# A recommendation tower on one core: one-hot tiles issued a step ahead of their lookups, products in runs of three tiles in the last block, and the last z block and three dense layers in two halves of the batch

**Profiler page.** How to read it: one execution, slowest core, us unless ns; L and a number is a source line. 1 busy time by engine, 2 the same in 40 slices (tenths; PEclk the granted TensorE clock), 3 DMA queues, 4 the chain that set the end, 5 groups by cost and what they waited for, 6 DMA issues and landing times.

```text
span 219.5 us, 3186 instructions
## 1 busy us (share of the span) xinstructions
PE 194.5 (89%) x1276; PEld 60.4 (28%) x1276; DVE 143.3 (65%) x140; ACT 41.8 (19%) x55; POOL 135.1 (62%) x202
## 2 busy tenths in 40 slices
PE   2599956568489999999998999999989999899895
PEld 1244512111122222232323232323322232222341
DVE  3599924743506889899967658899964566455310
ACT  3977820000020002001111021101011121101323
POOL 7998988898988888888888888600022222204000
PEclk9999996676758999999999999999999999999999
DMA  5999900000000000000000000000000000000000
GB/s 151 290 323 410 330 12 15 9 12 9 12 15 12 10 12 17 13 12 10 15 12 12 13 14 11 12 3 1 1 1 3 0 0 0 0 3 1 0 0 0
DMA packets 6682, 9.75 MB, mean 44 GB/s; under 512 B 1974, under 2 KB 4470, under 8 KB 6667
## 3 DMA queue, kind: packets, MB, share of 16 engines
q1 hardware_dynamic: 3722, 8.03, 11.2%
q0 software_dynamic: 2944, 1.51, 3.8%
HBM read 9.53 MB, written 0.00 MB: 43 GB/s over the span
## 4 chain that ended last, share of the span: by engine, by line
PE 87%; DVE 5%; ACT 4%; issue 3%; POOL 1%; DVEq 0%; POOLq 0%
PE ps L554 32%; PE ps L567 23%; PE ps L578 9%; PE ps L521 9%; PE ps L516 5%; PE ps L591 3%; DVE prod L475 3%; PE ps L532 2%; PE ps L502 2%; PE ps L586 2%; DVE hot L460 1%; ACT lower L403 1%; ACT ids_half L398 1%; PE ps L597 1%; ACT eT L412 1%
## 5 line engine op out<-in xcount | busy, mean ns | idle before, releaser
L475 DVE TENSOR_TENSOR prod<-ps,eT 128x1024 f32<-128x1024 f32 (+1 forms) x100 | 110.9, 1165 | 56.2 <-PE ps L554 46.3
L370 POOL DMA_INDIRECT gathered<-tbl,ids_sb x92 | 92.9, 1010 | 15.3 <-issue 15.0
L554 PE MATMUL ps<-eT,w_sb 32*128 32x512 f32 (+2 forms) x380 | 76.3, 663 | 2.6 <-ACT eT L413 1.5
L567 PE MATMUL ps<-prod,sel 128*32 128x512 f32 x380 | 53.5, 619 | 0.0
L384 POOL TENSOR_TENSOR tabs<-tabs 128x512 f32<-128x512 f32 x8 | 10.1, 1268 | 52.1 <-ACT tabs L433 52.1
L554 PEld LDWEIGHTS ps<-eT,w_sb 32*128 32x128 f32 (+2 forms) x380 | 23.9, 189 | 53.9 <-issue 34.4
L460 DVE TENSOR_SCALAR hot<-ids_half,row_of 125x2048 bf16<-125x2048 f16 x34 | 28.3, 899 | 4.1 <-ACT ids_half L398 4.1
L377 POOL MEMSET pause<- 128x256 f32 x91 | 30.3, 333 | 0.1
L516 PE MATMUL ps<-hot,tabs 125*32 125x512 bf16 x136 | 16.0, 456 | 12.5 <-DVE hot L460 10.3
L521 PE MATMUL ps<-hot,lower 125*32 125x512 bf16 x272 | 25.5, 455 | 0.0
L578 PE MATMUL ps<-z_sb,w_sb 128*128 128x512 f32 x40 | 20.3, 621 | 1.4 <-ACT eT L416 1.4
(11 more groups left out here) (30 smaller groups left out, 46.1 us busy)
## 6 DMA issues: line engine op xcount, KB each, us to landing
w_sb<-w SPq DMA_DIRECT2D x1, 1536.0 KB
gathered<-tbl,ids_sb POOLq DMA_INDIRECT x92, 2.3
tabs<-hot SPq DMA_DIRECT2D x3, 448.0 KB
w_sb<-wst SPq DMA_DIRECT2D x1, 640.0 KB, 13.1
w_sb<-wst SPq DMA_DIRECT2D x1, 576.0 KB, 11.9
tabs<-hot SPq DMA_DIRECT2D x1, 560.0 KB
w_sb<-wst SPq DMA_DIRECT2D x1, 512.0 KB, 10.4
w_sb<-w SPq DMA_DIRECT2D x1, 512.0 KB
```

Of the source, the lines that this page charges most:

```text
L370: pool.indirect_dma_start(gathered[J][:, b, K * r:K * r + K], None, tables[f], bass.IndirectOffsetOnAxis(ap=ids_sb[:, F * b + f:F * b + f ...
L475: dve.tensor_tensor(prod[:, p % XSLOTS, 0:n, :], ps[:, s:s + n, :], eT[:, I:I + 1, :].broadcast_to([P, n, B]), ALU.mult).then_inc(multipli ...
L554: mm = pe.matmul(ps[:, 2 * (p % TSLOTS) + i - first, :], w_sb[rows, w_tile(q), :], eT[rows, J, :], start=True, stop=True)
L567: mm = pe.matmul(z_ps[K * (u % G):K * (u % G) + K, :], sel[:, u // G, :], prod[:, p % XSLOTS, t - FIRST_TILE[p], :], start=(u < G), stop=( ...
```

**Old kernel.**

- time before, median of 3 runs: 221.22 us (219.29 to 221.88)
- profiled execution: 221.21 us, span 219.5 us
- PE busy: 194.5 us (89%)
- DVE busy: 143.3 us (65%)
- POOL busy: 135.1 us (62%)
- ACT busy: 41.8 us (19%)
- granted TensorE clock, mean: 0.946
- chain that ended last: PE 87%, DVE 5%, ACT 4%, issue 3%, POOL 1%

**Reference program.**

```python
e = jnp.stack([tbl_f[ids[:, f]] for f in range(39)], axis=1)        # 512 x 39 x 32
# for each pair (row, col), row < col:
z = jnp.einsum('bpc,apc,bpa->bp', e[:, ROW, :], w, e[:, COL, :])    # w: 32 x 741 x 32
h = jnp.concatenate([z, dense_ctx], axis=1)                         # 512 x 757
h = jnp.maximum(h @ W_top1 + b_top1, 0.0)                           # 512 x 512
h = jnp.maximum(h @ W_top2 + b_top2, 0.0)                           # 512 x 256
return h @ W_top3                                                   # 512 x 1
```

**Patch.** Three things. "hot" steps are put in the list apart from "look" steps; VectorE makes one-hot tiles at "hot", TensorE uses them at "look", and each "hot" stands at least one step ahead of the "look" that needs it. There are still six one-hot buffers. In the last block (three fields) a product of VectorE takes three tiles, in two groups of three PSUM banks; the other blocks stay at two tiles. The last z block's copy, its part of layer one, and layers two and three are each done as two halves of 256 samples, with banks of their own.

```diff
+HALVES = [slice(0, B // 2), slice(B // 2, B)]
...
-PAIRS = [(q, i, min(2, QUADS[q][2] - i)) for q in range(NQUAD) for i in range(0, QUADS[q][2], 2)]
...
-TSLOTS = 3
-XSLOTS = 6
+TBANKS = 6
+XTILES = 12
+RUNS, RUN_BANK, RUN_SLOT = [], [], []
+for _q in range(NQUAD):
+    _n = 2 if FIELDS_IN[QUADS[_q][0]] == G else 3
+    for _i in range(0, QUADS[_q][2], _n):
+        _k = sum(FIELDS_IN[QUADS[_run[0]][0]] == FIELDS_IN[QUADS[_q][0]] for _run in RUNS)
+        RUNS.append((_q, _i, min(_n, QUADS[_q][2] - _i)))
+        RUN_BANK.append(_n * (_k % (TBANKS // _n)))
+        RUN_SLOT.append(_n * (_k % (XTILES // _n)))
...
+def run_ahead(p, at):
+    return max([i + 1 for i in range(p) if at[i] < at[p] + RUNS[p][2] and at[p] < at[i] + RUNS[i][2]], default=0)
...
-    steps += [("ids", 0), ("lower", 0), ("ids", 1), ("look", 0, 0, 3), ("lower", 1), ("ids", 2), ("look", 0, 3, 8),
-              ("keep", 0), ("lower", 2), ("ids", 3), ("look", 1, 0, 8), ("lower", 3), ("keep", 1), ("look", 2, 0, 8),
-              ("keep", 2), ("quad", 0), ("look", 3, 0, 2), ("quad", 1), ("look", 3, 2, 5), ("quad", 2),
-              ("look", 3, 5, 8), ("quad", 3), ("look", 3, 8, 10), ("keep", 4), ("keep", 3)]
+    steps += [("ids", 0), ("lower", 0), ("ids", 1), ("hot", 0, 0, 8), ("look", 0, 0, 3), ("lower", 1), ("ids", 2),
+              ("look", 0, 3, 8), ("keep", 0), ("lower", 2), ("ids", 3), ("hot", 1, 0, 8), ("look", 1, 0, 8),
+              ("lower", 3), ("keep", 1), ("hot", 2, 0, 8), ("look", 2, 0, 8), ("keep", 2), ("hot", 3, 0, 4),
+              ("quad", 0), ("look", 3, 0, 2), ("hot", 3, 4, 6), ("quad", 1), ("look", 3, 2, 4), ("hot", 3, 6, 8),
+              ("quad", 2), ("look", 3, 4, 6), ("hot", 3, 8, 10), ("quad", 3), ("look", 3, 6, 10), ("keep", 4),
+              ("keep", 3)]
...
-        h1_ps = [ps[:, bank, :] for bank in (1, 5, 2, 3)]
-        h2_ps = [ps[:, bank, :] for bank in (0, 4)]
-        y_ps = z_ps[0:1, :]
+        h1_ps = [[ps[:, bank, of] for bank in banks] for of, banks in zip(HALVES, [(1, 5, 2, 3), (0, 4, 7, 6)])]
+        h2_ps = [[ps[:, bank, of] for bank in banks] for of, banks in zip(HALVES, [(1, 5), (2, 3)])]
+        y_ps = [ps[0:1, bank, of] for of, bank in zip(HALVES, (0, 4))]
...
             for step in PLAN:
-                if step[0] == "look":
+                if step[0] == "hot":
...
                         dve.wait_ge(t_made, p + 1)
...
-                        if p >= XSLOTS:
-                            dve.wait_ge(summed, SUMS_THROUGH[p - XSLOTS])
-                        s = 2 * (p % TSLOTS)
-                        dve.tensor_tensor(prod[:, p % XSLOTS, 0:n, :], ps[:, s:s + n, :],
+                        if run_ahead(p, RUN_SLOT):
+                            dve.wait_ge(summed, SUMS_THROUGH[run_ahead(p, RUN_SLOT) - 1])
+                        s, x = RUN_BANK[p], RUN_SLOT[p]
+                        dve.tensor_tensor(prod[:, x:x + n, :], ps[:, s:s + n, :],
                                           eT[:, I:I + 1, :].broadcast_to([P, n, B]), ALU.mult).then_inc(multiplied, 1)
...
-                        if p >= TSLOTS:
-                            pe.wait_ge(multiplied, p - TSLOTS + 1)
+                        if run_ahead(p, RUN_BANK):
+                            pe.wait_ge(multiplied, run_ahead(p, RUN_BANK))
...
+            for i, of in enumerate(HALVES):
+                for m in range(M1):
+                    if m == 0:
+                        pe.wait_ge(z_kept, NZ + i)
...
+                    pe.matmul(h1_ps[i][m], w1_sb[:, NZ - 1, P * m:P * m + P], z_sb[:, NZ - 1, of],
+                              start=True, stop=True).then_inc(h1_made, 1)
+            for i, of in enumerate(HALVES):
+                for k in range(M1):
+                    pe.wait_ge(h1_kept, M1 * i + k + 1)
...
+                    for m in range(M2):
+                        mm = pe.matmul(h2_ps[i][m], w2_sb[:, k, P * m:P * m + P], h1_sb[k][:, of],
+                                       start=(k == 0), stop=(k == M1 - 1))
...
+            for i, of in enumerate(HALVES):
+                for k in range(M2):
+                    pe.wait_ge(h2_kept, M2 * i + k + 1)
+                    mm = pe.matmul(y_ps[i], w3_sb[:, k:k + 1], h2_sb[k][:, of], start=(k == 0), stop=(k == M2 - 1))
+                mm.then_inc(y_made, 1)
```

More of the change, by code:

```diff
@@ L71 @@
 WTILES = W_BASE[NBLK]
-PAIRS = [(q, i, min(2, QUADS[q][2] - i)) for q in range(NQUAD) for i in range(0, QUADS[q][2], 2)]
[L75 to L78, removed]
-TSLOTS = 3
-XSLOTS = 6
+TBANKS = 6
[8 more added lines that the diff above has]
+        RUN_SLOT.append(_n * (_k % (XTILES // _n)))
+NRUN = len(RUNS)
+RUN_OF_TILE = [p for p, (_, _, n) in enumerate(RUNS) for _ in range(n)]
+FIRST_TILE = [TILE_BASE[q] + i for q, i, _ in RUNS]
+def run_ahead(p, at):
+    return max([i + 1 for i in range(p) if at[i] < at[p] + RUNS[p][2] and at[p] < at[i] + RUNS[i][2]], default=0)
 ZTILES = P // G
@@ L183 @@
 EARLY = [s[1:] for s in PLAN if s[0] == "early"]
-SUMS_THROUGH = [next(i + 1 for i, s in enumerate(SUMS) if s[1] + s[2] >= FIRST_TILE[p] + PAIRS[p][2])
-                for p in range(NPAIR)]
+SUMS_THROUGH = [next(i + 1 for i, s in enumerate(SUMS) if s[1] + s[2] >= FIRST_TILE[p] + RUNS[p][2])
+                for p in range(NRUN)]
 assert sorted(TURNS) == list(range(NBLK))
@@ L223, in dlrm_tower @@
         w_sb = sb("w_sb", [P, WTILES, P])
-        prod = sb("prod", [P, XSLOTS, 2, B])
+        prod = sb("prod", [P, XTILES, B])
         row_int = {n: sb(f"row_int{n}", [P, n], I32) for n in ROW_SETS}
@@ L248, in dlrm_tower @@
         h_early = [tabs[:, M1 * B * i:M1 * B * (i + 1)].rearrange("p (m b) -> p m b", m=M1) for i in range(2)]
[L250 to L253, removed]
+        h1_sum = [prod[:, m, :] for m in range(M1)]
+        h1_sb = [prod[:, M1 + m, :] for m in range(M1)]
+        h2_sb = [prod[:, 2 * M1 + m, :] for m in range(M2)]
+        y_sb = prod[0:1, 2 * M1 + M2, :]
         ps = ctx.enter_context(nc.psum_tensor("ps", [P, 8, B], F32))
@@ L345, in _ @@
                                          dense_t[2 * i:2 * i + 2, :]).then_inc(dense_in[step[1]], 16)
-            sp.wait_ge(y_kept, 1)
+            sp.wait_ge(y_kept, len(HALVES))
             sp.dma_start(y.rearrange("b o -> o b"), y_sb).then_inc(y_out, 16)
@@ L418, in _ @@
                     act.wait_ge(summed, step[2])
-                    act.activation(z_sb[:, step[1], :], z_ps, ACT.Copy).then_inc(z_kept, 1)
+                    if step[1] < NZ - 1:
+                        act.activation(z_sb[:, step[1], :], z_ps, ACT.Copy).then_inc(z_kept, 1)
+                    else:
+                        for of in HALVES:
+                            act.activation(z_sb[:, step[1], of], z_ps[:, of], ACT.Copy).then_inc(z_kept, 1)
                 elif step[0] == "early":
@@ L433, in _ @@
                         act.activation(h_early[1][:, m, :], side_ps, ACT.Copy).then_inc(early_kept, 1)
[L434 to L441, removed]
+            for i, of in enumerate(HALVES):
+                for m in range(M1):
+                    act.wait_ge(h1_added, M1 * i + m + 1)
+                    act.activation(h1_sb[m][:, of], h1_sum[m][:, of], ACT.Relu).then_inc(h1_kept, 1)
+            for i, of in enumerate(HALVES):
+                for m in range(M2):
+                    act.wait_ge(h2_made, M2 * i + m + 1)
+                    act.activation(h2_sb[m][:, of], h2_ps[i][m], ACT.Relu, bias=b2_sb[:, m:m + 1]).then_inc(h2_kept, 1)
+            for i, of in enumerate(HALVES):
+                act.wait_ge(y_made, i + 1)
+                act.activation(y_sb[:, of], y_ps[i], ACT.Copy).then_inc(y_kept, 1)
         @block.vector
@@ L464, in _ @@
                     J, I, _ = QUADS[q]
-                    for p in range(NPAIR):
-                        if PAIRS[p][0] != q:
+                    for p in range(NRUN):
+                        if RUNS[p][0] != q:
                             continue
-                        n = PAIRS[p][2]
+                        n = RUNS[p][2]
                         dve.wait_ge(t_made, p + 1)
@@ L471, in _ @@
                             dve.wait_ge(eT_made, turns(J))
-                        if p >= XSLOTS:
-                            dve.wait_ge(summed, SUMS_THROUGH[p - XSLOTS])
-                        s = 2 * (p % TSLOTS)
-                        dve.tensor_tensor(prod[:, p % XSLOTS, 0:n, :], ps[:, s:s + n, :],
+                        if run_ahead(p, RUN_SLOT):
+                            dve.wait_ge(summed, SUMS_THROUGH[run_ahead(p, RUN_SLOT) - 1])
+                        s, x = RUN_BANK[p], RUN_SLOT[p]
+                        dve.tensor_tensor(prod[:, x:x + n, :], ps[:, s:s + n, :],
                                           eT[:, I:I + 1, :].broadcast_to([P, n, B]), ALU.mult).then_inc(multiplied, 1)
[L477 to L483, removed]
+            for i, of in enumerate(HALVES):
+                for m in range(M1):
+                    dve.wait_ge(h1_made, M1 * i + m + 1)
```

(49 more changed lines are left out.)

**After the run.** New time over old: 0.9347, so faster.

The changed kernel takes 207.0 us (median of 4 runs, 205.13 to 209.4), the kernel before 221.55 us beside it (219.29 to 224.46). The ratio is 0.9347, with a 95% interval from 0.9226 to 0.9468. Ratios here compare undisturbed executions only, so they can differ a little from the ratio of two medians. The profiled execution took 206.8 us with a span of 205.1 us, 14.4 us under the span before.

What follows compares the result with a forecast made beforehand. TensorE and VectorE taking turns from 34 to 62 us carried the gain, capped by the gathers at 13 us; with 3 us from the last block and 0.5 from the halves, 16.5 us gave 204.7, predicted 205 us, range 201 to 211.

Steps and rivals of the forecast that it cites:

- The first stretch: 34 to 62 us, TensorE and VectorE alternating: tiles made a step ahead, with smaller gains up to 68 us, save 10 to 17 us.
- the turns and the clock: 34 to 62 us: ending the alternation gains 8 us at clock 0.68, about 13 at full clock.
- the limit at full clock: 34 to 62 us: at full clock TensorE needs 12.4 us, VectorE leads, and the gain is about 13 us.
- The cap by the gathers: Block 7's gathered rows, usable near 103 us and transposed at 116.97 before, let the front move up at most about 14 us.
- what is left behind the cap: Gain of the first stretch remaining after the gathers limit it at block 7: taken as 13 us.
- The three-tile runs: Last block: one product of three tiles with two bank groups saves 3 us of 27 us, TensorE being held by two-tile products.
- The halves: Last z copy and layers: a dropped wait and shorter copies, against twice as many weight loads, net 0.5 us.
- a wait for an activation: End of the kernel: splitting into 256 samples drops a 0.7 us wait for the activation of 0.69 us.
- twice as many weight loads: End of the kernel: 256-sample matmuls double the weight loads, costing about 0.7 us.
- The way to the other side: Weight loads hold 256-column matmuls, three-bank groups stall, one-hot waits only move: ends near 224 us; chance of slower 0.01.

**Why the prediction was right, and where its terms were off.**

The prediction was 205 us with a range from 201 to 211; measured were 207.0. The main cause is the order of the one-hot tiles. Before, VectorE made the tiles of the last table's lookup behind the products of the quad ahead, and those products waited for TensorE, so the two engines took turns between 29 and 62 us: TensorE waited 10.3 us for one-hot tiles and worked at a mean clock of 0.68. Issued a step ahead, the tiles are there when the lookup comes; those waits are gone, the clock is 1.00, and at the transpose of block 5 the kernel is 20.2 us ahead (65.16 us against 85.33). The order alone, put into the kernel before, gave 209.4 us against 219.5; the rest of the change with the old order back took 219.7 us beside 219.5 (ratio 0.982, with an interval from 0.969 to 0.995, as its runs scatter). By the ratios that is 4.7% and 1.8%, and 6.5% for the whole change.

The first stretch gives more than the prediction had, before any cap. It said 10 to 17 us, and the trace shows 17.2 at the first transpose and 20.2 at the second. Both parts were named, the turns and the clock, and the runs size them. When the old order was kept and TensorE's idle time filled with full-array matmuls, the clock stayed at 1.00 and the lead at block 5 was 8.6 us; by difference the remaining 11.6 us are turn-taking. The 8.6 us are those of one execution; over all its runs that filling gained 4.3 us by the medians (215.3 against 219.5, ratio 0.982), so the clock's part differs between executions.

The prediction took VectorE for the limit at full clock, with 13 us of work and 2 us of ends. Here TensorE set the pace: it waited for no one-hot tile and no product, and the four quads with the lookup ran from 31.26 to 42.5 us, 30.78 to 59.8 before. Part of this is that VectorE makes four of that lookup's ten one-hot tiles ahead of its first product, where it had idled 3.9 us.

The transposes that open the next stretch took 1.09 us at the low level of the clock and 0.63 at the high one. The Trainium skill, "TensorE: Matmul & The Clock Gate", section "What's actually happening", says that the gate is at half rate by default and that recent activity opens it. The two kernels agree: from 34 to 62 us TensorE was busy 18.3 of 28 us at 0.68 before, and 26.5 of 28 us at 1.00 after. Busy time alone does not give the clock, though: with the old order and small matmuls of 16 rows in the gaps it was busy 13.70 of 15 us at 0.67.

The cap by the gathers was right in kind, and block 7 was the block that set it. The prediction said that block 7 would be usable near 103 us and that the front could move up by at most 14 us there. TensorE in fact waits 3.37 us for it and starts at 104.38 us, a lead of 12.6. A wait of 2.45 us at block 6 was not forecast: the last gather of block 6 had left at 76.64 us before, and left at 78.92 after, while the transposes were by then 20 us ahead. Shown by experiment: with the pauses between gathers cut from 256 to 64 elements, the changed kernel took 198.9 us, 8.1 us less than 207.0, with no wait for gathered rows and a lead of 20.0 us kept through to block 9; the same cut in the kernel before gave nothing (221.3 us against 219.5, ratio 1.006 with an interval from 0.999 to 1.013).

The term that was mis-sized is what is left behind the cap. The prediction took 13 us, and it is 10.6. Two things make it so, of about the same size. The gathers came 2.3 us later: the last one of block 7 left at 101.98 us, 99.71 before, and the transpose started 2.4 us behind it; without that delay the lead at block 7 would have been 14.9 us, not 12.6. And the prediction missed that waiting for a gather also costs the clock. Behind the wait of 3.37 us TensorE runs at half rate for a while: four transposes took 1.12 us, 0.66 elsewhere, and the next two matmuls of layer one 3.53 us, 1.98 elsewhere. These are the 2.0 us between the leads at blocks 7 and 8. Behind the wait of 2.45 us it runs at half rate too, but that costs nothing in the end, as the time would have gone into the wait for block 7. Of the 9.6 us of lead lost from block 5 to block 8, 5.8 are waiting and 3.8 are the half clock behind the two waits.

The three-tile runs were put at 3 us, and gave 3.5 us by the trace (37.5 us from the transpose of block 9 to the last z copy, 40.9 before), but not by the mechanism that was forecast. The prediction had TensorE held by VectorE's products of 1.2 us. TensorE waited for them only 0.38, 0.36 and 0.36 us before, and waits 1.95 us once after. What shrank is its own work: the same 70 instructions for tiles in this block take 13.32 us, 17.52 before. Three tiles issued together take 1.13 us, two take 1.13 as well, and one alone takes 1.12; the runs of two had split the three, and each split cost one more 1.12 us. The first line is one tile in the kernel before, the second three tiles in the kernel after (one tile is two instructions):

```profile
195.13 1.12 PE L554 MATMUL ps<-eT,w_sb 32*128 32x512 f32 x2 [0.36 <-DVE prod L475]
...
172.09 1.13 PE L579 MATMUL ps<-eT,w_sb 32*128 32x512 f32 x6 [1.95 <-DVE prod L498]
```

So the size of this term was right by luck. With the clock falling behind that one wait, as in the run with the old order, the three-tile runs are worth 1.9 us.

The halves were put at 0.5 us and gave 0.3, but two terms of that step were wrong and cancelled. It expected 0.7 us from a wait for an activation that would go, and 0.7 us lost to twice as many weight loads. Neither exists. The 16 matmuls of 256 columns of layer two took 6.91 us and the 8 of 512 columns 6.87; and the last layer's first matmul had no gap to lose, as the activation of the first output already ran beside the last matmul of the second. What came is the shorter first and last copy, 0.22 us each.

The way to the other side, a kernel slower than before, did not happen: the matmuls of 256 columns were not held by weight loads, the three-bank groups made TensorE wait only once, and the waits for one-hot tiles from 29 to 62 us are gone rather than moved.

**What to carry to other kernels.**

Where two engines follow one list of steps, look for steps of one engine that don't depend on the other and stand behind steps that do; hoist them by one step, and count both the waits and the clock that falls with them (here 11.6 us, and 8.6 us in the profiled execution). Before you book the gain, write down when each later input arrives and how much slack it has: here a slack of 14 us at one gathered block capped a lead of 20 us, and a supply that is far too early today may be the limit after the change. Before you put a gain down to a wait, compare the busy time of the same instructions on both sides: in the last block the waits for products did not shrink, the tiles did, from 17.52 to 13.32 us. When a cap turns into waiting, charge the low clock behind the last wait as well (here 2.0 us).

**What the runs showed of the hardware that was not expected.**

From 34 to 49 us busy time of TensorE did not tell whether its clock held. Filled with fp16 matmuls of 16 rows, TensorE was busy 13.70 of 15 us and the granted clock was 0.67, as without the filling (9.87 us busy, 0.68); filled with fp32 matmuls over 128 rows and 128 columns it was busy 13.88 us at 1.00. The two fillings differ in rows, columns and number type at once, and which of them counts no run here shows.

Tiles that read different fields of 32 rows each, issued one behind the other, took TensorE no longer than one of them: one fp32 tile took 1.12 us, two 1.13 and three 1.13.

In the first 22 us matmuls can run at half rate where the profile grants 1.00. With the order alone changed, TensorE did 65 matmuls from 14 to 22 us, 120 in the changed kernel, both busy for all 8 us and both at a granted clock of 1.00; that cost 3.75 us there, and is one source of the scatter between executions of one kernel.

Halving the width of fp32 matmuls of 128 rows from 512 to 256 samples cost nothing: 3.69 against 3.70 us for layer one's last part with twice as many weight loads.

A gather instruction on GpSimd takes 0.95 us beside VectorE's fp32 products and mostly 1.20 to 1.31 us beside one-hot tiles, and a pause of 0.33 us then up to 0.78. In the changed kernel the last gather left 2.3 us later than before. The order of the one-hot tiles does not account for that by itself: with the order alone it left 0.85 us later, and with the old order and the rest of the change 2.0 us later. These are lines from its timeline, the first two while VectorE makes one-hot tiles (it does so from 37.37 to 38.87 us), the last two while it makes products only:

```profile
37.03 1.31 POOL L386 DMA_INDIRECT gathered<-tbl,ids_sb  x1 [0.17 <-issue]
38.34 0.78 POOL L393 MEMSET pause<- 128x256 f32 x1
...
48.63 0.95 POOL L386 DMA_INDIRECT gathered<-tbl,ids_sb  x1 [0.17 <-issue]
49.58 0.33 POOL L393 MEMSET pause<- 128x256 f32 x1
```

The Trainium skill, "GPSIMD Engine Reference", section "Key points", says that GpSimd shares its SBUF interfaces with VectorE and contends with some kinds of its instructions. These rows agree that one kind slows GpSimd and another does not; no run here took the one-hot tiles away by themselves, so what makes up the 2.3 us stays open.
